# Bounding GpSimd's indirect transfers in flight: row scatters and MoE gathers

### Which function is being tuned?

```python
xn = _layernorm(x, axis=-1)
x = x + time_mix(xn) + moe(xn)

def time_mix(x):
    x_prev = jnp.pad(x[:, :-1, :], ((0, 0), (1, 0), (0, 0)))
    k, v = (x * mix_k + x_prev * (1 - mix_k)) @ W_k.T, (x * mix_v + x_prev * (1 - mix_v)) @ W_v.T
    r = sigmoid((x * mix_r + x_prev * (1 - mix_r)) @ W_r.T)
    return (r * wkv_scan(k, v, decay, first)) @ W_o.T

def moe(x):
    shared = (silu(x @ shared_gate) * (x @ shared_up)) @ shared_down
    probs, idx = top_k(softmax(x @ router), 2)
    coef = sum(one_hot(idx, 8) * probs[..., None], axis=2)
    expert_out = (silu(x @ gate[e]) * (x @ up[e])) @ down[e]      # for each expert e
    return sum_over_e(expert_out * coef[:, e]) + shared
```

### Which lines change?

Before it starts a run of four scatters (two blocks), GpSimd waits until the run before the last has landed; for this each of the four runs that fit into `xs` gets a semaphore of its own, and SyncE waits for the two that belong to a half. Before the gathers of block j, GpSimd waits until those of block j-2 have landed. The stores of the time-mix output signal one semaphore for each group in place of one for each half group.

```diff
--- before.py
+++ after.py
@@ -208,7 +208,7 @@
         self.xp = s.sb("xp", [P, 2, 2, KC, GT], F16)
         self.xp_in = [s.sem(f"xp_in{p}") for p in range(2)]
         self.mixed_late = [s.sem(f"mixed_late{p}") for p in range(2)]
-        self.rows_out = [s.sem(f"rows_out{p}") for p in range(2)]
+        self.rows_out = [s.sem(f"rows_out{p}") for p in range(4)]
         self.owner = s.sb("owner", [P, TILE_AT[PARTS], E])
         self.expert = s.sb("expert", [P, TILE_AT[PARTS]])
         self.expert_i = s.sb("expert_i", [P, TILE_AT[PARTS]], I32)
@@ -1947,6 +1947,8 @@
     PRODS = 4
     HALVES = TG * C // GT
     XP = 2
+    FLIGHT = 2
+    RUNS = XP * TG // FLIGHT
     CHUNKS = NT // TG
     ROUTED = 4
     wT, mix, unmix = late_weights.mixT, late_weights.mix, late_weights.unmix
@@ -2012,7 +2014,7 @@
         half_done = s.sem("half_done")
         out_done = s.sem("out_done")
         OUTS = len(outs)
-        out_stored = [s.sem(f"out_stored{h}") for h in range(OUTS)]
+        out_stored = [s.sem(f"out_stored{h}") for h in range(OUTS // HALVES)]
         mixed_late = routing.mixed_late
         const_in = s.sem("const_in")
         xs_in = [s.sem(f"xs_in{p}") for p in range(XP)]
@@ -2041,7 +2043,7 @@
             if h // HALVES >= G - B:
                 eng.wait_ge(xm_done, NW * (h // HALVES + 1))
             else:
-                after(eng, out_stored[h % OUTS], 16 * (h // OUTS))
+                after(eng, out_stored[h // HALVES % len(out_stored)], 16 * HALVES * (h // OUTS))
 
         def groups(step, depth):
 
@@ -2061,7 +2063,8 @@
                     sp.dma_start(dst[:, part], parts_d[part, :, :, g * GT:(g + 1) * GT]).then_inc(landed, 16)
 
             def load_rows(c):
-                after(sp, xs_out[c % XP], 16 * TOP * TG * (c // XP))
+                for i in range(TG // FLIGHT):
+                    after(sp, xs_out[c % XP * (TG // FLIGHT) + i], 16 * TOP * FLIGHT * (c // XP))
                 sp.dma_start(xs[:, c % XP], xn_d[c * GT:(c + 1) * GT, :].rearrange("(j p) c -> p j c", p=P))\
                     .then_inc(xs_in[c % XP], 16)
 
@@ -2093,8 +2096,8 @@
             groups(step, 5)
             for signal in retired:
                 sp.sem_clear(signal)
-            for h in range(OUTS):
-                sp.wait_ge(out_stored[h], 16 * (G - B) * HALVES // OUTS)
+            for stored in out_stored:
+                sp.wait_ge(stored, 16 * (G - B) * HALVES // len(out_stored))
 
         @block.gpsimd
         def _(pool):
@@ -2108,10 +2111,13 @@
                 for i in range(TG):
                     j = c * TG + i
                     part = max(part for part in range(PARTS) if PART_AT[part] <= j)
+                    run = j // FLIGHT
+                    if j % FLIGHT == 0 and run >= 2:
+                        pool.wait_ge(xs_out[(run - 2) % RUNS], 16 * TOP * FLIGHT * ((run - 2) // RUNS + 1))
                     for k in range(TOP):
                         nc.gpsimd.indirect_dma_start(
                             rows_d[part], bass.IndirectOffsetOnAxis(slot_i[:, k, j:j + 1], 0), xs[:, c % XP, i], None)\
-                            .then_inc(xs_out[c % XP], 16)
+                            .then_inc(xs_out[run % RUNS], 16)
 
         @block.vector
         def _(dve):
@@ -2314,7 +2320,7 @@
                 at = use * GT + b * T + half * GT // HALVES
                 nc.scalar.dma_start(mixed_d[at:at + GT // HALVES, :].rearrange("(j p) c -> p j c", p=P),
                                     out(h).rearrange("p (j c) -> p j c", c=C)).then_inc(
-                                        mixed_late[b] if h // HALVES >= G - B else out_stored[h % OUTS], 16)
+                                        mixed_late[b] if h // HALVES >= G - B else out_stored[h // HALVES % len(out_stored)], 16)
 
             def step(m, at):
                 new, old, last = at[0], at[1], at[3]
@@ -2525,7 +2531,7 @@
                 after(sp, turned, n - XT)
                 if n == 0:
                     for rows_out in routing.rows_out:
-                        sp.wait_ge(rows_out, 16 * TOP * NT // 2)
+                        sp.wait_ge(rows_out, 16 * TOP * NT // len(routing.rows_out))
                 sp.dma_start(xt(n), rows_d[part][i * SLOTS:(i + 1) * SLOTS, :].rearrange("(h p) c -> p h c", p=P))\
                     .then_inc(xt_in[n % XT], 16)
 
@@ -2573,6 +2579,8 @@
                 at = j % GATHERS
                 if j >= GATHERS:
                     pool.wait_ge(finished, j - GATHERS + 1)
+                if j >= 2:
+                    pool.wait_ge(gathered[(j - 2) % GATHERS], 16 * TOP * ((j - 2) // GATHERS + 1))
                 for k in range(TOP):
                     nc.gpsimd.indirect_dma_start(
                         yg[:, at, k], None, results_d[part], bass.IndirectOffsetOnAxis(slot_i[:, k, j:j + 1], 0))\
```

### What does the profiler show before the change?

One profiled execution on the slowest core, in us unless ns is written; L12 is line 12 of the kernel. 1 busy time (PEld: TensorE's weight loads), 2 busy tenths in 40 slices (PEclk: granted clock), 3 DMA queues, 4 the chain that ended last, 5 costly groups with the idle time before them and its releaser, 6 DMA issues. The chain is left out here.

```text
span 1444.0 us, 31010 instructions
## 1 busy us (share of the span) xinstructions
PE 1277.8 (88%) x11206; PEld 641.0 (44%) x11206; DVE 1204.9 (83%) x2268; ACT 1043.5 (72%) x1372; POOL 359.1 (25%) x586
## 2 busy tenths in 40 slices
PE   4777999999999999999999979998588675799987
PEld 2444433343433334333333325766344333477754
DVE  6897889998998989889999637999769987755668
ACT  3553499899999999999999976665376763266642
POOL 3221002231122211120200115322000576100575
PEclk9988599999999999999999989999799888899999
DMA  6888312330404223032430055973561255866775
GB/s 202 269 256 240 70 50 48 69 64 15 109 13 82 52 39 91 6 87 48 83 84 2 10 123 172 281 248 122 195 205 44 91 176 170 290 200 206 234 226 188
DMA packets 159207, 186.38 MB, mean 129 GB/s; under 512 B 18900, under 2 KB 135380, under 8 KB 158036
## 3 DMA queue, kind: packets, MB, share of 16 engines
q1 hardware_dynamic: 136056, 151.45, 37.6%
q0 software_dynamic: 6144, 16.79, 3.7%
q10 hardware_dynamic: 16864, 16.26, 3.2%
HBM read 100.81 MB, written 83.36 MB: 128 GB/s over the span
## 5 line engine op out<-in xcount | busy, mean ns | idle before, releaser
L1395 ACT ACTIVATE att_prob<-att_score,late_score_scale 128x1024 f32<-128x1024 f32 (+3 forms) x640 | 587.1, 990 | 51.2 <-PE att_score L1518 45.9
L1364 DVE TENSOR_REDUCE att_m_part<-att_mx 128x1 f32<-128x512 f32 (+3 forms) x928 | 542.7, 645 | 53.0 <-PE att_mx L1458 24.9
L1498 PE MATMUL att_pv<-att_prob,early_v 128*32 128x256 f32 (+3 forms) x4096 | 322.2, 403 | 0.6 <-POOL att_prob L1321 0.3
L1452 PE MATMUL att_mx<-early_kop,early_qop 48*128 48x512 f16 (+3 forms) x1168 | 297.4, 358 | 4.6 <-DVE att_neg_m L1334 2.1
L1518 PE MATMUL att_score<-early_qop,early_kop 50*128 50x512 f16 (+3 forms) x1280 | 259.2, 354 | 4.8 <-ACT att_prob L1395 1.7
L1321 POOL TENSOR_SCALAR_AFFINE_SELECT att_prob<-att_prob 128x256 f32<-128x256 f32 x256 | 102.9, 407 | 576.0 <-ACT att_prob L1395 573.0
L1452 PEld LDWEIGHTS att_mx<-early_kop,early_qop 48*128 48x128 f16 x1168 | 90.1, 95 | 147.3 <-DVE att_m_part L1364 95.5
L1498 PEld LDWEIGHTS att_pv<-att_prob,early_v 128*32 128x32 f32 x4096 | 90.4, 108 | 123.6 <-issue 86.3
L2347 PE MATMUL rwkv_prod<-blend_xm,late_mixT 128*128 128x512 f32 x192 | 100.6, 677 | 35.2 <-ACT rwkv_kvr L2302 29.1
L1518 PEld LDWEIGHTS att_score<-early_qop,early_kop 50*128 50x128 f16 x1280 | 71.4, 93 | 116.8 <-ACT att_prob L1395 85.7
L2577 POOL DMA_INDIRECT moe_yg<-results,routing_slot_i x64 | 65.9, 1030 | 131.4 <-issue 130.0
(11 more groups left out here) (276 smaller groups left out, 1915.5 us busy)
## 6 DMA issues: line engine op xcount, KB each, us to landing
va<-qkv_v SPq DMA_DIRECT2D x8, 1024.0 KB, 6.7
early_v<-va SPq DMA_DIRECT2D x8, 1024.0 KB, 5.3
moe_xt<-rows SPq DMA_DIRECT2D x30, 256.0 KB, 3.6
rows<-att_zeros SPq DMA_DIRECT2D x8, 928.0 KB, 6.5
early_kop<-qk SPq DMA_DIRECT2D x48, 128.0 KB, 4.4
routing_xp<-parts SPq DMA_DIRECT2D x24, 256.0 KB, 4.3
results<-moe_y ACTq DMA_DIRECT2D x24, 256.0 KB, 3.0
results<-blend_x ACTq DMA_DIRECT2D x22, 256.0 KB, 2.6
```

The costliest lines, as they stand in the source:

```text
L1364: nc.vector.tensor_reduce(cells[:, sides[0]:sides[-1] + 1, some], mx[:, banks[0]:banks[-1] + 1, 0:len(hps) * w].rearrange("p a (h w) -> p ...
L1395: nc.scalar.activation(prob[:, r % (PROBS * HP), :, n0:], score[:, at % 2, :, n0:], ACT.Exp, scale=late_weights.score_scale[:, 0:1])\
L1452: op = nc.tensor.matmul(bank[:, n * w:(n + 1) * w], qop[rows, slot, t, hp, i * P:(i + 1) * P], kop[rows, slot, hp, c * GT:c * GT + w], sta ...
L1498: op = nc.tensor.matmul(pv[at, cols], v[:, slot, j, at], prob[:, (st * HP + h // 2) % (PROBS * HP), h % 2, cols], start=(j == 0), stop=(j ...
```

### How fast was the old version?

| | us |
|---|---|
| time, median of 3 runs (lowest to highest) | 1444.36 (1440.55 to 1445.34) |
| the profiled execution's own time | 1445.72 |
| its span | 1444.0 |
| busy: PE, DVE, ACT, POOL | 1277.8, 1204.9, 1043.5, 359.1 |
| of POOL: 64 scatters, 64 gathers | 69.7, 65.9 |

### What did the forecast say?

The prediction took the chain of waits through the expert tiles, where VectorE adds gathered rows in order, to set the end. Scatters 0 and gathers about 1 us on 1444.4 gave 1445.4 us, range 1441 to 1450.

### What happened to the run time?

Run time went up by 0.66%.

The changed kernel takes 1453.65 us (median of 11 runs, 1448.51 to 1459.12), the kernel before 1444.05 us (11 runs, 1440.55 to 1448.62): 9.6 us more, a ratio of 1.0066 with a 95% interval of 1.0046 to 1.0085. The profiled execution took 1457.87 us, its span is 1455.8 us.

A forecast was written before the change was run, and what follows sets the result against it.

The forecast's parts named there:

- the scatter waits and the coarser signals cost nothing: Time-mix scatters: nearly every wait finds its signal there, coarser store signals cover stores three groups old; term 0.
- the 1.27 and 1.25 us: Steps the prediction gave between starts of the 64 scatters (1.27 us) and of the 64 gathers (1.25 us).
- a landing counts from the start of its issue: Gathers: middle landing of 3.9 us counted from issue start, against a check about 3.45 us after block j-2's second gather.
- GpSimd would wait 0.2 to 0.5 us every second block: Gathers: block j waits for block j-2, 0.2 to 0.5 us every second block, 3 to 5 us over all 32.
- most of it would be slack: End of the gathers: last one starts at 1430.78, lands about 1434.7, and VectorE wants it after 1437.06 us.
- the second pair of blocks is the tight place: Expert tiles: its last gather lands about 1359.4, VectorE adds from 1359.38; a 0.5 to 1.5 us delay reaches the end.
- The way to the slower side that was named: Gathers: landings count from issue end, two blocks take about 6.3 us, kernel near 1449 us; slower by over 0.3%: 0.22.

### Why was the prediction wrong?

The prediction was 1445.4 us, within 1441 to 1450, most likely no change; the kernel took 1453.65 us against 1444.05, a ratio of 1.0066 (1.0046 to 1.0085). The main cause is the wait of each block's gathers for those of two blocks back. It stops GpSimd's issue for 15.1 us in all, and VectorE, which adds the gathered rows in a fixed order, then waits 11.5 us for gathers in eight places where it waited for none. With that wait alone taken out of the change the kernel took 1444.42 us (ratio 1.0006); with nothing but that wait added to the kernel before, 1459.32 us in 4 runs (ratio 1.0112, 1.007 to 1.0153).

- That the scatter waits and the coarser signals cost nothing: right. The scatter waits found their landings done, or nearly so: no scatter started more than the ordinary 0.30 us after the one ahead of it because of them, and with the scatter waits and the new signals alone the kernel took 1444.42 us (ratio 1.0006, 0.9984 to 1.0028). One row was read a little short on the way: the first and last of 64 scatters are 88.0 us apart, 1.40 us for each, and those of the gathers 84.3 us, 1.34 us for each; the 1.27 and 1.25 us are the steps in the middle, as a few issues take up to 2.0 us.
- That a landing counts from the start of its issue, and not from the end: right. A gather that started at 1349.03 us with a landing of 6.9 us let the block that waited for it start at 1356.63 us; counted from the end of its issue, at 1350.19 us, it would have landed at 1357.1 us, after that start.
- **That GpSimd would wait 0.2 to 0.5 us every second block, 3 to 5 us over all 32: this is the step that failed.** The mechanism was right, its size three to five times too small: 15.1 us. The sum itself was short: 0.2 to 0.5 us at each of 16 places is 3 to 8 us. The stops came about as often as forecast, 13 in 30 waits, but took 1.2 us each. The forecast set the landing in the middle, 3.9 us, against the 3.45 us to the check and the 3.75 us to the next start. Two things were missed. First, GpSimd does not start again when the landing is there but 0.7 to 0.8 us later, so a landing stops it from about 3.05 us on (3.75 - 0.7), and most landings are above that. Second, landings range from 2.7 to 6.9 us (2.7 to 5.8 us in the kernel before, so this could be read ahead), and an early one gives back nothing of what a late one cost. A late one can be free where the stop ahead of it has already made room: a landing of 6.2 us, right behind that of 6.9, stopped nothing. Stops of 3.9, 2.9, 2.7 and 2.2 us (0.3 us of each is the ordinary gap) make 10.4 of the 15.1 us. By an estimate, 0.4 us for each of the 13 stops, the late restart (0.7 us against the ordinary gap of 0.3) accounts for at most 5.2 us and the spread of the landings for the rest. At a distance of three blocks, where only a landing over 5.55 us can stop it, landings of up to 6.0 us cost nothing that can be measured (1445.33 us, ratio 0.9998).
- That most of it would be slack, the last gather landing 2.4 us before it is wanted: the slack was read rightly, and its use followed from the wrong size. GpSimd was stopped by about 3 us in the run in which only the last ten blocks waited, and that kernel did not get slower (1446.26 us, ratio 1.0012). With 15.1 us the last gather started at 1445.81 in place of 1430.78 us, and VectorE waited 1.38 us for it just before the end.
- That the second pair of blocks is the tight place, with a delay of 0.5 to 1.5 us "partly repeated": there VectorE waited 1.6 us. But among the expert tiles all waits made only 3.7 us; the other 7.8 us came in the shared-expert groups behind them (0.9, 3.7, 1.9 and 1.4 us), for which the sum had no term. There, one or two pairs are added in each group. GpSimd needs about 10 us to issue the four blocks of two pairs (eight steps of 1.25 us), and such a group took VectorE only 8.6 us before the change, so a lead that GpSimd has lost does not come back there. Before, GpSimd was eight blocks ahead at the first of these additions (block 14); now it is four ahead, VectorE meets it in four of the five groups, and one group took 12.7 us in place of 8.6 us. That the waits of VectorE carry the loss to the end is read from the trace; no run moved its additions.
- The 11.5 us of VectorE's waits and the 10.6 us by which the stretch from the first gather to the end grew agree: behind the expert tiles VectorE had waited 5.8 us for ScalarE, and now waits 4.2 us, so 1.6 us came back, which leaves 9.9 us. The other 0.7 us was not traced. The two waits, before and after:

```profile
DVE moe_hid L2605 <- ACT moe_silu L2724: 5.8, 1, 5.8
```

```profile
DVE moe_hid L2613 <- ACT moe_silu L2732: 4.2, 1, 4.2
```

- The way to the slower side that was named, landings counted from the end of the issue, is not what happened. A stop of the right kind and near the right size was reached by another road, the restart and the spread.

The Trainium skill, in "Perfetto Trace Analysis", section "DMA Instruction — SWDGE (GPSIMD)", says that the end of such an instruction marks when its descriptors are written, not when the data has moved. This trace agrees: the gather at 1349.03 us is over in 1.16 us and lands after 6.9 us.

The Trainium skill, in "DMA: Bandwidth & Descriptors", section "Anatomy of one DMA — SWDGE (gpsimd) path", gives a fixed part of about 2.0 us and the bytes over 436 GB/s; for the 128 KB of one gather that is an estimate of 2.3 us. The measured landings are 2.9 us in the middle when one block is in flight, 3.7 us with two, and 6.9 us at most, beside the tile traffic. By that estimate the change would have stopped nothing, as only a landing over 3.05 us stops GpSimd here; the measurement decides.

### What carries over to other kernels?

A bound on transfers in flight has to be set against the late landings, not the one in the middle: the distance in issue time, less the issuing engine's restart, should be about the longest landing that the trace shows, or more. Here six in flight were free, four cost 9.6 us and two 79 us. Idle time of a GpSimd that only issues transfers looks free at a quarter of busy time, but its lead over an engine that consumes in order is a store of slack. The stops should be added up along the whole stream and compared with that lead at each place of use, as one average per block hides that an early landing does not pay for a late one.

### What did the runs show of the hardware?

- GpSimd starts its next indirect DMA 0.69 to 0.80 us after the landing that it waits for (31 stops with one block in flight; 0.70 to 0.76 us in seven longer stops of the changed kernel; landings are read to 0.1 us). VectorE starts within 0.1 us, in all eight of its waits: a gather that started at 1351.74 us landed after 6.2 us, at 1357.94, and VectorE's addition starts at 1358.01. Back to back, GpSimd's gathers stand only 0.30 us apart. What fills the 0.7 us stays open.
- One of the longer waits stands beside a lower granted clock of TensorE. In the changed kernel TensorE idled 4.69 us ahead of the 24 output products at 1430.03 us, and they took 5.30 us in place of 2.79:

```profile
1430.03 5.30 PE L104 MATMUL moe_out_ps<-moe_down_p,moe_hid_p 128*128 128x256 f16 x24 [4.69 <-DVE moe_base L2659]
```

  The stretches of the changed kernel around it (busy time of PE, PEld, DVE, ACT and POOL, then the granted clock, DMA share and GB/s):

```profile
1417.00:1429.00 12.00, 7.97 (x48) 4.62 (x48) 7.98 (x15) 2.61 (x4) 7.62 (x8) 1.00 0.70 220
1429.00:1440.00 11.00, 9.97 (x45) 5.76 (x46) 8.52 (x15) 2.34 (x4) 8.28 (x9) 0.69 0.49 143
```

  The granted clock of 0.69 is a mean of both levels, 2.4 and 1.2 GHz. It cost nothing here: VectorE, which needs these products, was itself held by a gather until 1437.74 us, and they were done at 1435.33. That the idle time brought the lower clock is not shown: in the kernel before the granted clock of the same stretch, 1429 to 1440 us, is 0.84.
